# Modulated attention and expert block on eight cores: keys without padding, score passes in pairs of 32-row tiles, setup by halves, modelled PSUM banks

### Which function is being tuned?

```python
mod = (silu(c) @ wmod).reshape(8, 6, 1, -1)
sa, ca, ga, sb, cb, gb = (mod[:, i] for i in range(6))
ga = (2 * (ga >= 0) - 1) * maximum(abs(ga), 0.25)            # and gb likewise
h = layernorm(x) * (1 + ca) + sa
q, k = gelu(rope(h @ wq + bq)), gelu(rope(h @ wk + bk))      # 16 heads of 8
v = gelu(h @ wkv + bkv) @ wv + bv
attn = softmax(where(causal, -inf, q @ k.T / sqrt(8)))
x = x + ga * ((attn @ v) @ wo + bo)
h = layernorm(x) * (1 + cb) + sb
s = sigmoid(h @ gate_w.T)
chosen = top_k(s + expert_bias, 8)                           # weights 2.826 * s / sum of the chosen s
y = sum over chosen e of weight_e * (silu(h @ wg_e.T) * (h @ wu_e.T)) @ wd_e.T
y = y + (silu(h @ wg_sh.T) * (h @ wu_sh.T)) @ wd_sh.T        # the shared expert
x = x + gb * y
```

### What does the change do?

- Keys are stored once, 128 x 4 x 512, lane under lane, with no zeros. A row or column product takes 32 contraction rows of one lane; two lanes at a time form a pair that writes two adjacent banks, and one reduction or exponential reads both. Splitting the maxima goes from VectorE to GpSimd.
- x, the rotation table, normalisation, projections, rotation, gelu, and the stacking of queries and keys go by halves of 256 tokens, and the scheduler now also orders these steps. Identity and mask are built on GpSimd instead of loaded; the casts of the identity go to ScalarE; the modulation weights are loaded in two parts; the transfers that spread the keys are gone.
- The expert weights are loaded only after the fourth projection product, and are split later (entries of at least 19000 and 17000 ns in the model).
- The scheduler assigns every PSUM tile its bank or pair of banks by the model's times, with a limit per kind of tile.

The core of the diff:

```diff
-        q_stack, k_stack = sb("q_stack", [P, QUADS, S], F32R), sb("k_stack", [P, QUADS, LANES, S], F32R)
-
-        qm_stack = sb("qm_stack", [P, 2, HT], F32R)
+        q_stack, k_stack = sb("q_stack", [P, QUADS, S], F32R), sb("k_stack", [P, QUADS, S], F32R)
+        qm_stack = sb("qm_stack", [P, PARITY, HT], F32R)
...
-            sp.dma_start(xt[:, :, :], x.rearrange("(n p) e -> p n e", p=P)).then_inc(x_loaded, 16)
-            sp.dma_start(mod_sb[:, :], mod_in).then_inc(mod_loaded, 16)
+            rows = x.rearrange("(n p) e -> p n e", p=P)
+            sp.dma_start(xt[:, 0:HN, :], rows[:, 0:HN, :]).then_inc(x_loaded[0], 16)
             sp.dma_start(proj_sb[:, :], proj_in).then_inc(proj_loaded, 16)
-            sp.dma_start(trig_sb[:, :, :], trig).then_inc(trig_loaded, 16)
-            sp.dma_start(mask_sb[:, :].bitcast(U16), mask).then_inc(mask_loaded, 16)
-            sp.dma_start(wg_raw[:, :, :], wg).then_inc(wg_loaded, 16)
+            sp.dma_start(xt[:, HN:NT, :], rows[:, HN:NT, :]).then_inc(x_loaded[1], 16)
+            sp.dma_start(trig_sb[:, :, half(1)], trig[:, :, half(1)]).then_inc(trig_loaded[1], 16)
+            sp.dma_start(wmod_sb[:, :], wmod_in).then_inc(wmod_loaded, 16)
             sp.dma_start(wv_sb[:, :], wv).then_inc(wv_loaded, 16)
             sp.dma_start(late_sb[:, :], late_in).then_inc(late_loaded, 16)
+
+
+            sp.wait_ge(pe_proj, 4)
+            sp.dma_start(wg_raw[:, :, :], wg).then_inc(wg_loaded, 16)
             sp.dma_start(wu_raw[:, :, :], wu).then_inc(wu_loaded, 16)
             sp.dma_start(wd_raw[:, :, :], wd).then_inc(wd_loaded, 16)
-            sp.wait_ge(pool_zero, 2 + QUADS)
-            sp.wait_ge(act_units, unit_no["keys", QUADS - 1] + 1)
...
-            for g in range(1, QUADS):
-                pool.memset(k_stack[:, g, :, :].bitcast(F32), 0.0).then_inc(pool_zero, 1)
-                if g == 2:
-
-                    pool.wait_ge(dve_rot, 2)
-                    pool.tensor_tensor(rot[:, 0, 0, :], rot[:, 0, 0, :], rot[:, 0, 1, :], ALU.add).then_inc(pool_rotated, 1)
...
+            def rotated(h, t):
+                pool.wait_ge(dve_rot, proj_no[h, 2 * t + 1] + 1)
+                pool.tensor_tensor(rot[:, t, 0, half(h)], rot[:, t, 0, half(h)], rot[:, t, 1, half(h)], ALU.add).then_inc(rot_added[h], 1)
...
+            def split_maxima(h, g):
+                q = quad(h, g)
+                pool.wait_ge(dve_rows, rows_done[(h, g, 0, PAIRS - 1) if h == 0 else (h, g, 3, PAIRS - 1)])
+                if q >= 2:
+                    pool.wait_ge(pe_turns, q - 1)
+                dst = mcol[:, q % 2, :, :].rearrange("p n (c r) -> p n c r", c=LANES)
+                pool.tensor_copy(dst[:, :, :, MROW], mx[:, q % 2, :, :]).then_inc(pool_split, 1)
+                pool.wait_ge(pool_split, 2 * q + 1)
+                pool.tensor_tensor(dst[:, :, :, MROW + 1], mx[:, q % 2, :, :], dst[:, :, :, MROW].bitcast(F32), ALU.subtract).then_inc(pool_split, 1)
...
+            act.activation(identb[:, :], ident[:, :], ACT.Copy).then_inc(act_const, 1)
+            act.activation(identr[:, :], ident[:, :], ACT.Copy).then_inc(act_const, 1)
...
+            def probabilities(h, g, b, p):
+                if g >= 2:
                     act.wait_ge(pe_pv, pv_no[h, g - 2, HN * (h + 1) - 1] + 1)
...
+                act.wait_ge(pe_cols, col_no[h, g, b, p] + 1)
+                width = 512 if (h, b) == (1, 0) else 384
+                act.activation(probs[h][:, g % 2, 2 * p:2 * p + 2, 512 * b:512 * b + width], two_banks("col", h, g, b, p)[:, :, 0:width],
+                               ACT.Exp, scale=SCALE).then_inc(act_cols, 1)
...
-            v.tensor_copy(identb[:, :], ident).then_inc(dve_const, 1)
-            v.tensor_copy(identr[:, :], ident).then_inc(dve_const, 1)
...
+            def keys(h, g):
+                dve.wait_ge(pe_keys, stack_no["keys"][h, g] + 1)
+                v.tensor_scalar(k_stack[:, g, half(h)], bank("keys", h, g)[:, 0:HT], kbias, None, ALU.add).then_inc(dve_keys, 1)
...
+            def row_max(h, g, t, p):
+                q = quad(h, g)
+                dve.wait_ge(pe_rows, row_no[h, g, t, p] + 1)
+                if q >= 2:
+                    dve.wait_ge(pool_split, 2 * (q - 1))
+                heads = slice(2 * p, 2 * p + 2)
+                src = two_banks("row", h, g, t, p)
                 if h == 0:
-                    tile_, dst = row_tile(n), mx[:, 0, :] if t == 0 else mx[:, 1, 2 * t - 2:2 * t]
-                elif t < LANES:
-                    tile_, dst = row_tile(n), mx[:, 3, t:t + 1]
+                    v.tensor_reduce(mx[:, q % 2, 1, heads], src[:, :, 0:2 * P], AX.X, ALU.max).then_inc(dve_rows, 1)
+                    v.tensor_reduce(mx[:, q % 2, 0, heads], src[:, :, 2 * P:3 * P], AX.X, ALU.max).then_inc(dve_rows, 1)
                 else:
-                    tile_, dst = row_tile(n)[:, 0:384], mx[:, 2, t - LANES:t - LANES + 1]
-                v.tensor_reduce(dst, tile_.rearrange("p (a c) -> p a c", a=dst.shape[1]), AX.X, ALU.max).then_inc(dve_rows, 1)
-
...
+                    v.tensor_reduce(mx[:, q % 2, t - HN, heads], src[:, :, 0:(t + 1) * P], AX.X, ALU.max).then_inc(dve_rows, 1)
...
+            def stack(which, h, g):
                 t = ("queries", "keys").index(which)
...
+                pe.wait_ge(pool_sel, 6)
+                pe.wait_ge(act_gelu, 2 * gelu_no[h, t] + 2)
+                pe.wait_ge(dve_lo, lo_no[h, t] + 1)
+                dst = bank(which, h, g)[:, 0:HT]
+                mm(dst, sel[:, 2 * t, g, :], qk_hi[:, t, half(h)], start=True, stop=False, skip_group_check=True)
+                mm(dst, sel[:, 2 * t + 1, g, :], qk_lo[:, t, half(h)], start=False, stop=True,
+                   skip_group_check=True).then_inc((pe_queries, pe_keys)[t], 1)
+
+            def row_pair(h, g, t, p):
+
+                pe.wait_ge(act_queries, stack_no["queries"][h, g] + 1)
+                pe.wait_ge(dve_keys, max(stack_no["keys"][i, g] + 1 for i in range(h + 1)))
...
+                dst = two_banks("row", h, g, t, p)
+                tiles = ((1, 0, 2 * P), (0, 2 * P, P)) if h == 0 else ((t, 0, (t + 1) * P),)
+                for i, (tile, at, width) in enumerate(tiles):
+                    for c in range(2):
+                        lane = slice(LANE * (2 * p + c), LANE * (2 * p + c + 1))
+                        mm(dst[:, c, at:at + width], q_stack[lane, g, tile * P:(tile + 1) * P], k_stack[lane, g, 0:width],
+                           start=(i == 0), stop=False, skip_group_check=True, tile_position=(LANE * (2 * p + c), 0))
+                at, n = (P, 2) if h == 0 else (t * P, 1)
+                for c in range(2):
+                    last = mm(dst[:, c, at:at + n * P], identb[:, :], mask_sb[:, :].rearrange("p (a c) -> p a c", a=1).broadcast_to([P, n, P]),
+                              start=False, stop=True, skip_group_check=True)
+                last.then_inc(pe_rows, 1)
...
+            def col_pair(h, g, b, p):
+                pe.wait_ge(act_turns, quad(h, g) + 1)
+                dst = two_banks("col", h, g, b, p)
                 for j in range(2):
-                    block = j + 2 * (k // LANES)
+                    block = j + 2 * b
                     q0 = max(P * block - HT * h, 0)
-                    last = mm(unit_tile(u)[:, HT * j:HT * (j + 1) - q0], k_stack[:, g, k % LANES, block * P:(block + 1) * P],
-                              qm_stack[:, quad(h, g) % 2, q0:HT], start=(j == 0), stop=True, skip_group_check=True)
-                last.then_inc(pe_units, 1)
+                    for c in range(2):
+                        lane = slice(LANE * (2 * p + c), LANE * (2 * p + c + 1))
+                        last = mm(dst[:, c, HT * j:HT * (j + 1) - q0], k_stack[lane, g, block * P:(block + 1) * P],
+                                  qm_stack[lane, quad(h, g) % 2, q0:HT], start=(j == 0), stop=True, skip_group_check=True,
+                                  tile_position=(LANE * (2 * p + c), 0))
+                last.then_inc(pe_cols, 1)
...
+HELD = dict(row=2, col=2, gate_up=3, down=2, queries=3, keys=3, proj=4)
...
+        split.append(add("act", 730, ("high_weights", j), at=19000))
         split.append(add("pool", 1760, ("low_weights", j), split[-1]))
-    gated = [add("pool", 1760, ("gated_weights", j)) for j in range(len(PIECES))]
-
-
-    dve_row, turned, pe_turn, done_cols, attended, masked = [], [], [], [], {}, {}
+    gated = [add("pool", 1760, ("gated_weights", j), gate, at=17000) for j in range(len(PIECES))]
...
+    def take(step, n, at):
+
+        room = vacant(n)
+        fit = [b for when, b in room if when <= at] or [min(room)[1]]
+        first = max(fit) if n == 1 else min(fit)
+        bank_of[step] = list(range(first, first + n))
+        before[step] = [tile_in[b][1] for b in bank_of[step] if tile_in[b] is not None]
+        for b in bank_of[step]:
+            tile_in[b] = ("pe", step)
```

(168 more changed lines are left out.)

849 lines of the change are left out of this document (382 added, 467 removed).

### Where does the old version spend its time?

One profiled execution on the slowest core, in us unless ns is written; L12 is line 12 of the kernel. 1 busy time (PEld: TensorE's weight loads), 2 busy tenths in 40 slices (PEclk: granted clock), 3 DMA queues, 4 the chain that ended last, 5 costly groups with the idle time before them and its releaser, 6 DMA issues.

```text
span 125.1 us, 2563 instructions; the slowest of 8 cores (123.2 to 125.1 us)
## 1 busy us (share of the span) xinstructions
PE 113.9 (91%) x856; PEld 84.6 (68%) x856; DVE 91.8 (73%) x242; ACT 81.1 (65%) x199; POOL 69.5 (56%) x109
## 2 busy tenths in 40 slices
PE   5969985899859999999999999999999999999970
PEld 2256323463646666677656688899998989999960
DVE  5778985499999866757897785437876897777751
ACT  4052039999957145677664878748659977888860
POOL 8619379997897624305050230804677785556660
PEclk9986999999997799999999999999999999999998
DMA  2999992000340000000000000000000001000001
GB/s 84 161 299 308 317 337 123 0 5 3 74 96 0 0 3 5 0 0 0 0 5 0 0 5 0 3 0 5 0 0 0 3 5 42 0 0 0 5 0 42
DMA packets 2872, 6.03 MB, mean 48 GB/s; under 512 B 395, under 2 KB 2092, under 8 KB 2476
## 3 DMA queue, kind: packets, MB, share of 16 engines
q1 hardware_dynamic: 2860, 5.88, 16.2%
HBM read 5.09 MB, written 0.26 MB: 43 GB/s over the span
## 4 chain that ended last, share of the span: by engine, by line
PE 59%; DVE 13%; POOL 8%; issue 7%; DMA 5%; ACT 4%; SPq 1%; POOLq 1%; DVEq 0%
PE banks L868 10%; PE banks L967 9%; PE banks L882 9%; PE banks L843 8%; DMA proj_sb<-in_proj 5%; PE banks L950 5%; PE banks L952 5%; PE banks L951 5%; DVE mx L638 3%; POOL k_stack L286 3%; DVE k_stack L618 3%; PE banks L845 2%; DVE mcol L651 1%; PE banks L853 1%; ACT q_stack L392 1%
## 5 line engine op out<-in xcount | busy, mean ns | idle before, releaser
L336 POOL TENSOR_TENSOR xt<-xt,qk 128x256 f32<-128x256 f32 x33 | 24.2, 733 | 15.0 <-ACT qk L483 13.1
L638 DVE TENSOR_REDUCE mx<-banks 128x1 f32<-128x512 f32 (+3 forms) x44 | 26.6, 638 | 6.9 <-PE banks L845 6.6
L444 ACT ACTIVATE probs<-banks 128x384 f32<-128x384 f32 (+1 forms) x48 | 23.9, 526 | 11.3 <-PE banks L868 10.7
L323 POOL TENSOR_SCALAR_AFFINE_SELECT probs<-probs 128x256 f32<-128x256 f32 x32 | 12.8, 408 | 29.1 <-ACT probs L444 29.0
L967 PE MATMUL banks<-wd_raw,hid 128*128 128x128 f32 x136 | 20.7, 278 | 0.6 <-DVE hid L731 0.5
L483 ACT ACTIVATE qk<-banks,comb 128x128 f32<-128x128 f32 x62 | 19.3, 368 | 3.0 <-PE banks L967 1.3
L722 DVE SCALAR_TENSOR_TENSOR qk<-qk,banks 128x256 f32<-128x256 f32 x34 | 14.2, 417 | 8.0 <-ACT qk L468 8.0
L868 PE MATMUL banks<-qm_stack,k_stack 128*128 128x256 f32 x96 | 19.2, 301 | 0.2
L843 PE MATMUL banks<-k_stack,q_stack 128*128 128x512 f32 (+1 forms) x44 | 19.3, 468 | 0.0
L967 PEld LDWEIGHTS banks<-wd_raw,hid 128*128 128x128 f32 x136 | 17.8, 190 | 1.2 <-DVE hid L731 0.9
L731 DVE TENSOR_TENSOR hid<-qk,banks 128x256 f32<-128x256 f32 x34 | 14.2, 419 | 3.7 <-PE banks L967 1.3
(11 more groups left out here) (126 smaller groups left out, 211.0 us busy)
## 6 DMA issues: line engine op xcount, KB each, us to landing
wg_raw<-in_wg SPq DMA_DIRECT2D x1, 1088.0 KB, 11.0
wu_raw<-in_wu SPq DMA_DIRECT2D x1, 1088.0 KB, 13.1
wd_raw<-in_wd SPq DMA_DIRECT2D x1, 1088.0 KB, 15.3
trig_sb<-in_trig SPq DMA_DIRECT2D x1, 512.0 KB, 8.4
k_stack<-trig_sb SPq DMA_DIRECT2D x4, 128.0 KB, 2.5
mod_sb<-in_mod SPq DMA_DIRECT2D x1, 384.5 KB, 5.3
proj_sb<-in_proj SPq DMA_DIRECT2D x1, 339.0 KB, 6.8
xt<-in_x SPq DMA_DIRECT2D x1, 256.0 KB, 3.1
```

What stands on the lines that cost most here:

```text
L336: pool.tensor_tensor(y, y, ye[:, n % 2, :], ALU.add).then_inc(pool_sum, 1)
L444: act.activation(dst, unit_tile(u)[:, 0:dst.shape[1]], ACT.Exp, scale=SCALE).then_inc(act_units, 1)
L638: v.tensor_reduce(dst, tile_.rearrange("p (a c) -> p a c", a=dst.shape[1]), AX.X, ALU.max).then_inc(dve_rows, 1)
```

### How long did it take before?

| what | value |
|---|---|
| time, median of 3 runs | 126.39 us (126.38 to 127.42) |
| profiled execution: its span, first to last instruction, slowest core | 125.1 us (cores 123.2 to 125.1) |
| PE busy, share of the span | 113.9 us, 91% |
| DVE busy | 91.8 us, 73% |
| ACT busy | 81.1 us, 65% |
| POOL busy | 69.5 us, 56% |
| bytes moved | 6.03 MB, mostly in the first 20 us |
| mean granted TensorE clock of the cores | 0.970 to 0.982 |

### What was expected?

TensorE mostly waiting on setup up to about 37 us, then full, was taken as the bound. 126.4 - 8 (setup) - 3.5 (score passes) + 1.5 (bank waits) = 116.4 us, range 110.0 to 122.5 us.

### Faster or slower?

Change in run time: +14.9%.

The changed kernel took 145.54 us (median of 6, 144.16 to 146.08) against 126.39 us before: ratio 1.1495, 95% interval 1.14 to 1.159. It is slower by 15%; the forecast was 116.4 us. In every execution its cores lie far apart (132.2 to 141.6 us in the profiled one), and the slowest sets the time.

A forecast was written before the change was run, and what follows sets the result against it.

The forecast's parts named there:

- TensorE is full, so work taken from it shortens the end directly: Dense stretch from 37.05 us on: TensorE busy 10.00 of 10 us, so less work there was to end the kernel sooner.
- The strongest way to the other side: Dense stretch: lanes do not overlap, bank pairs and late expert weights open gaps; 129 us, chance 0.10 for slower by over 1%.
- The overlap of two lanes: Score passes: 32-row products of two lanes overlap into two banks, shortening column and row products; counted at 3.5 us saved.
- The setup: Before the dense stretch: no zeroing of keys, work by halves, expert weights wait, fewer key copies and casts; net 8 us saved.
- first turn of maxima: End of the setup: put at 37.05 us in the kernel before, opening the dense stretch where TensorE is full.
- the first stack: Setup: TensorE's first stacking product, at 19.80 us in the kernel before, was to start 6.5 us earlier.
- the stretch behind it: Between 19.80 and 37.05 us: 3 us more saved, about 1.5 us given back to weight splitting and half 1's setup.
- Waits for pairs of banks: Score passes: a pair holds two banks until VectorE or ScalarE has read both; counted as 1.5 us lost.

### Why was the prediction wrong?

The prediction was 116.4 us, faster; the kernel took 145.54 us against 126.39 us before. The main cause is TensorE's clock. With score products that each use only 32 rows of the array, the engine's granted clock fell from 1.00 (2.4 GHz) to 0.50 (1.2 GHz) at 29 to 35 us and stayed there for 44 to 65 us, with the engine busy 9.26 us of the first and 10.00 us of each further 10 us (core 6). With all 128 rows in both score passes, and the same order, banks and waits, the clock came back within 3 to 10 us where it fell, and the kernel took 127.16 us: 18.4 of the 19.2 us lost were gone, although its products no longer overlap.

- **The failed step: "TensorE is full, so work taken from it shortens the end directly."** It counted work at the clock of the kernel before, 0.88 to 1.00 in the dense stretch, and never asked whether the new form of the products would keep it. Of the same 192 attention products, which the change leaves alone, one took 547 ns in the changed kernel, and 353 ns both in the kernel before and with full-row score products around them. The strongest way to the other side was put at 129 us, with pairs that don't overlap, waits for banks and late weights as its grounds; the clock was in neither.
- **The overlap of two lanes, counted at 3.5 us, exists; its worth in time is open.** Two products of 512 columns on 32 rows each take 0.79 us side by side and 1.22 us when both use the same rows. The Trainium skill, TensorE: Matmul & The Clock Gate, Part 3, says that tiles in separate row groups run at the same time; the trace agrees, with 0.79 us for two as for one. Four row products at full clock took 0.44 us on 32 rows and 0.58 to 0.66 us on 128, so there is a gain at either clock, but the clock takes back more.
- **The setup, counted at net 8 us, gave 8.2 us at the first turn of maxima**, 23.24 us against 31.48 us, and in part by luck: the first stack gained 4.9 us and not 6.5, the stretch behind it more than was counted. The prediction named 37.05 us as the first turn, from where the end would follow; that was the third turn, and it came at 34.82 us, only 2.2 us earlier. In between lies a step that it had priced too low: GpSimd's gating of the down weights stands in its order ahead of the second half's rotation and waits for the transfer until 26.34 us. With those three steps moved back the changed kernel took 142.08 us (two runs) instead of 145.54 us, and the one with full rows 122.81 us instead of 127.16 us.
- **Waits for pairs of banks, counted at 1.5 us of loss, were not the cause of the outcome.** With full rows the bank pairs and their waits stay as they are and the time is that of the kernel before (ratio 0.9984).
- **What the rest of the change is worth** shows when full rows and the moved steps come together: 122.81 against 126.78 us. What it would be worth with 32-row products at full clock can only be estimated. A core's time at half clock is 2 x (1 - mean clock) x span: 65 us on core 6 (0.771, 141.6 us), 44 us on core 4 (0.832, 132.2 us). A straight line through the 48 cores of six executions has 0.42 us of span for each such us and would meet zero at about 114 us (through the eight cores of the profiled execution at 116 us); no core had less than 44 us, so this reaches far. Two cores that kept the full clock with 96 further products of zeros mixed in took 125.3 and 124.8 us, with work in them that is worth 10 us by an estimate (in turn, 512 columns added 1.22 - 0.79 = 0.43 us at 1.2 GHz, so 96 products of 256 columns at twice that clock 10.3 us). A time is some 2.5 us above the span of its slowest core, so by both the changed kernel would have come out near the forecast's 116.4 us had the clock held. The kernel with full rows and the moved steps is hardly behind that: seven of its eight cores had spans of 116.4 to 118.6 us.

What is shown. The form of the score products decides whether a fallen clock comes back: with 128 rows it did in 3 to 10 us, and the mean clocks of the cores do not overlap (0.757 to 0.834 in six executions of the changed kernel, 0.932 to 1.000 in eleven with full rows). It also bears on the fall: with GpSimd's wait moved away, all eight cores fell with 32-row products, one of them on an engine that had been busy 1.56, 1.98 and 2.00 us of three stretches of 2.00 us; with full rows and the same moved steps none of the eight fell there. Zeros in some of the rows did no harm: the kernel before padded its keys with zeros to 128 rows and kept mean clocks of 0.970 to 0.982. By and large, the more rows were in use, the earlier in the program the clock was back. Apart from the products of zeros, all these kernels have the same order of steps on TensorE; the count is of score products done when the clock came back, in one profiled execution of each:

| score products | us at half clock | done, of 160 |
|---|---|---|
| 32 rows, one after the other (158.34 us) | 75 to 79; one core 55 and again 14 | 160; that core 136 at first |
| 32 and 32 side by side (the changed kernel, 145.54 us) | 44 to 65 | 136 on five cores, 160 on three |
| 64 rows, one after the other (154.58 us) | 58; one core 79 | 136 to 138; one core 160 |
| 32 and 32, with 96 products of zeros on 128 rows (161.73 us) | 38 to 65 | 98 to 118; one core 140 |
| row pass 32 and 32, column pass 128 (140.61 us) | 34 to 44 | 108 to 116 |
| 64 and 64 side by side (138.47 us) | 34 to 44 | 106 to 130 |
| 128 rows (127.16 us) | 3 to 10 on six cores, two never fell | 47 to 51 |

What is open. Two products of 64 rows side by side fill the array and still did not do what 128 rows do, so rows in use at one moment are not the whole of it. Every score product with fewer than 128 rows also addressed only a part of the array, and no run tells the two apart. Nor is it known why a few cores escape: with 32-row products and GpSimd's wait moved away one core of sixteen had about 17 us at half clock (mean 0.930) and took 121.5 us, and two with the products of zeros never fell.

The Trainium skill, TensorE: Matmul & The Clock Gate, Part 1, says that the clock is set by how busy the engine has been lately, and names two levels for an idle and a busy engine. The two levels agree with the stage tables (1.00 and 0.50, other values only where a stretch spans a change); busy as the records show it did not decide here, as 10.00 of 10 us at 0.50 shows.

### What carries over to other kernels?

Before a product is cut down to fewer rows of the array, ask what else feeds TensorE in that stretch: padding to 128 rows that looks like waste can be what holds the full clock, and losing it slows every matmul around, changed or not (here from 353 to 547 ns on average). Price a plan of TensorE work at both clocks, and check the granted clock first when a kernel with less work is slower. A step that waits for a late transfer should stand behind everything on its in-order engine that TensorE needs sooner.

### What did the runs show of the hardware?

- One stream of instructions can run at either clock. Of the eight cores of one execution with 96 full-row products of zeros among the 32-row ones, two kept the full clock (125.3 and 124.8 us) and others took up to 156.1 us. In the profiled execution of the changed kernel TensorE stayed low for 44 to 65 us though full, and came back on every core, on five of them with 24 of the 160 score products still to come.
- Score products of 128 rows bring a fallen clock back where those of 32 rows don't: 3 to 10 us against 44 to 65 us. Rows that hold only zeros serve as well: the kernel before, with padded keys, had mean clocks of 0.970 to 0.982.
- 96 full-row products of bf16 zeros among 160 score products of 32 rows brought the clock back earlier in the program (98 to 140 of the 160 done, against 136 to 160), but only after 38 to 65 us.
- Attention products that write 32 columns of the array, four at a time, ran in all these kernels, also in stretches at 1.00.
- Two 32-row products in separate row groups and banks cost no more than one (0.79 us), at 1.2 GHz.
